# Scores of a head pair in one product: block-diagonal keys in a ring of two tiles

## The chip, the cores and the metric

The kernel runs on all 8 cores of one Trainium2 chip. Each core works alone: two cores share one of the four batch rows, compute the first attention of that row both, and split the 512 query rows of the second attention between them. The metric is the device time in microseconds of the slowest core, the median of several runs. Profiles are of the slowest core of one execution (here core 5).

## The reference

Four blocks, each followed by a residual sum and a layer norm, on x of shape (4, 512, 128), fp32: a scan mixer; six layers of windowed attention plus feed-forward (nearly all of the time); one full attention; one gated feed-forward. The change touches the windowed attention alone (16 heads of 64, windows of 32 queries that see their own 32 keys and the 32 before):

```python
def attn_layer(x, Wqkv, qs, ksc, Wo):            # called DEPTH = 6 times
    q, k, v = split_heads(x @ Wqkv)
    q = l2norm(q) * qs; k = l2norm(k) * ksc      # then both are rotated
    ...
    bk2, bv2 = look(bk), look(bv)                # 32 keys before + 32 own
    sim = einsum('bhwie,bhwje->bhwij', bq, bk2) * 8.0
    sim = where(mask, -max, sim)
    return einsum('bhwij,bhwje->bhwie', softmax(sim), bv2) @ Wo
```

## The kernel before

Channels stand on partitions for the residual stream; the 512 tokens are four tiles of 128. A slot `s` is one tile of one layer: 6 x 4 = 24 slots. The main loop has one iteration `p` per slot, and each engine's order in it is written by hand as a list of `at(stage, p - n, ...)`: one iteration holds the projection of slot p, the turning (transposing) of queries and keys and the scores of slot p-1, softmax and weighted values of slot p-2, output projection and feed-forward of slot p-3. Engines run in their own order and meet through semaphores alone; `claim` makes TensorE wait until the last reader of a PSUM bank is done.

One iteration on each engine, with the lines of the profile:

- TensorE: output projection (L415), turn keys (L355, two groups of four transposes), turn weights (L385) with `center` (L424) between, project (L347 to L349), `variance` (L429), project, weigh (L397, 32 products of 128x32 weights and 128 columns), gates (L438), turn queries (L355), project twice, values (L438), the mask (L369) and the scores (L375), turn the output (L405), project values twice, down (L451).
- ScalarE (ACT): `exponents` (L773), `split_x` (L727), `keep_turned` for the two key chunks (L769, PSUM to `kT`), `keep_probs` (L778) with `square_centered` (L746) between, `inverse_norms` (L739, L741), a square (L732), `deviation` (L701, L703, which makes `rstd`), a square, a table load (L690), gelu (L792), queries kept (L769), squares, a table load, roots, `keep_output` (L783), `keep_values` (L759).
- VectorE (DVE): `subtract_tops` (L1061, score minus the row's maximum, writes `probs`), sums, `scale_centered` (L1107, which needs ACT's `rstd` and makes `f_x`), four `rotate` (L1035), `scale_output` (L1077), `gate_values` (L1116), `tops` (L1050, needs the scores).
- GpSimd (POOL): rotary sums and scales (L1335, L1341), the low halves of the next layer's weights (L1315).

The scores of a slot: 8 head pairs x 4 windows x 2 heads = 64 products. A pair's two heads stand on partitions 0 to 63 and 64 to 127 of `qT` and `kT`, so each product uses half of the array's rows and a quarter of its columns, at `tile_position=(E * z, W * w)`; `kT` keeps a layer's four tiles with 32 zero columns ahead of them. Head z of pair j writes the columns `z * 512 + 64 * j` of the PSUM tensor `ps_s`; `subtract_tops` then writes them to `probs` in the order pair, head.

The profiler lists every fp32 product and its weight load as two records each: 3072 records of L375 are 24 x 64 products.

Of the kernel before, what the change touches and what calls it, by code (L numbers as in the profile page):

```python
# [26 lines left out]
ALU = mybir.AluOpType  # L27
ACT = mybir.ActivationFunctionType
# [3 lines left out]
B, T, C = 4, 512, 128  # L32
HALVES = CORES // B
P = 128
HC = C // 2
TILES = T // P
DEPTH, H, E, W = 6, 16, 64, 32
INNER = H * E
PAIRS = H // 2
# [4 lines left out]
CHUNK = 512  # L44
# [31 lines left out]
def program(nc, a, out):  # L76
    with ExitStack() as ctx:
        def sb(name, shape, dt=F32):
            return ctx.enter_context(nc.sbuf_tensor(name, shape, dt))
# [14 lines left out]
        xs_high, xs_low = sb("xs_high", [P, 2, P], F32R), sb("xs_low", [P, 2, P], F32R)  # L94
        products, qk, square = sb("products", [P, 4, 2, CHUNK]), sb("qk", [P, 4, CHUNK]), sb("square", [P, 4, CHUNK])
        norm2, rnorm = sb("norm2", [P, 2, 4, 8]), sb("rnorm", [P, 2, 4, 8])
        qT, kT = sb("qT", [P, PAIRS, P]), sb("kT", [P, PAIRS, W + T])
        v, v_block = sb("v", [P, 2, INNER]), sb("v_block", [P, 2, WINDOWS, INNER])
        top, probs = sb("top", [P, 2, H]), sb("probs", [P, 2, 2 * CHUNK])
        total, rtotal = sb("total", [P, 2, H]), sb("rtotal", [P, 2, H])  # L100
# [17 lines left out]
        here = QUERIES  # L118
# [2 lines left out]
        weights1 = spare[:, here:here + 8 * QUERIES].rearrange("p (u z n) -> p u z n", u=4, z=2)  # L121
        here += 8 * QUERIES
        sums1 = spare[:, here:here + 4 * QUERIES].rearrange("p (u z n) -> p u z n", u=2, z=2)
        late = kT[:, :, :].rearrange("p j n -> p (j n)")
        names = "y_sel x_sel q_norm0 q_norm1 q_sq0 q_sq1 r_total0 r_total1 c_mix c_cent c_sq c_rstd c_x c_past x_r x_k kk r_gate y2 c_out".split()
        L = {n: late[:, k * QUERIES:(k + 1) * QUERIES] for k, n in enumerate(names[:16])}
        late2 = qT[:, :, :].rearrange("p j n -> p (j n)")
# [6 lines left out]
        ps_s = ctx.enter_context(nc.psum_tensor("ps_s", [P, 2 * CHUNK], F32))  # L134
# [11 lines left out]
        bank_of, turn_bank, prob_bank, output_bank = ([bank[n] for n in uses] for uses in (PROJECTS, TURNS, PROBS, OUTPUTS))  # L146
# [13 lines left out]
        def many(name, n):  # L160
            return [sem(f"{name}{k}") for k in range(n)]
# [3 lines left out]
        squared, rotated, added, scaled, turned, kept = (many(n, 4) for n in ("squared", "rotated", "added", "scaled", "turned", "kept"))  # L165
        norm2_done, guarded, logged, rnorm_done, p_turned, p_kept, weighed, o_turned, o_kept, out_mm = (many(n, 2) for n in ("norm2_", "guarded", "logged", "rnorm", "p_turned", "p_kept", "weighed", "o_turned", "o_kept", "out_mm"))

        def heads(ap, e=E):
            return ap.rearrange("p (h e) -> p h e", e=e)
# [35 lines left out]
        def after(eng, semaphore, count):  # L205
            if count > 0:
                eng.wait_ge(semaphore, count)
# [5 lines left out]
        with nc.Block() as block:  # L213
# [90 lines left out]
            def _(pe):  # L304
                reader = {}

                def claim(name, semaphore, count):

                    if name in reader:
                        pe.wait_ge(*reader[name])  # L310
                    reader[name] = (semaphore, count)
                    return bank.get(name)
# [45 lines left out]
                def score(s, g):  # L358

                    t = s % TILES  # L360
                    pe.wait_ge(kept[g], s + 1)
                    pe.wait_ge(kept[2 + g], s + 1)
                    if g == 0:
                        claim("s", S["subtracted"], s + 1)
                        for w in range(WINDOWS):
                            k = 0 if t == 0 and w == 0 else 1
                            for z in range(2):
                                rows = slice(E * z, E * z + E)
                                nc.tensor.matmul(heads(ps_s[W * w:W * w + W, z * CHUNK:(z + 1) * CHUNK]), ident_bf[rows, E * z:E * z + W], mask[rows, k:k + 1, :].to_broadcast([E, PAIRS, 2 * W]),  # L369
                                                 start=True, stop=False, tile_position=(E * z, W * w), skip_group_check=True)  # L370
                    for pair in range(4 * g, 4 * g + 4):
                        for w in range(WINDOWS):
                            for z in range(2):
                                rows = slice(E * z, E * z + E)
                                last = nc.tensor.matmul(ps_s[W * w:W * w + W, z * CHUNK + E * pair:z * CHUNK + E * pair + 2 * W],  # L375
                                                        qT[rows, pair, W * w:W * w + W], kT[rows, pair, P * t + W * w:P * t + W * w + 2 * W],
                                                        start=False, stop=True, tile_position=(E * z, W * w), skip_group_check=True)
                    if g == 1:
                        last.then_inc(S["scored"], 1)

# [267 lines left out]
                for p in range(SLOTS + BEHIND):  # L648
# [23 lines left out]
                    in_last(key_norms2, p - 5, 0)  # L672
                    in_last(value_products, p - 5, 1)
                    at(score, p - 1, 0)
                    at(score, p - 1, 1)
                    in_last(key_norms2, p - 5, 1)
                    at(turn_output, p - 2, 0)
# [9 lines left out]
            def _(act):  # L687
# [73 lines left out]
                def keep_turned(s, c):  # L761
                    t, four = s % TILES, slice(4 * (c % 2), 4 * (c % 2) + 4)
                    act.wait_ge(turned[c], s + 1)

                    after(act, S["scored"], s if c < 2 else s - 2)
                    if s == 0:
                        act.wait_ge(S["set_up"], 9)
                    dst = qT[:, four, :] if c < 2 else kT[:, four, W + P * t:W + P * t + P]
                    nc.scalar.activation(dst, turn_bank[c].rearrange("p (k n) -> p k n", n=P), ACT.Copy).then_inc(kept[c], 1)  # L769

                def exponents(s):
                    act.wait_ge(S["subtracted"], s + 1)
# [144 lines left out]
                for p in range(SLOTS + BEHIND):  # L917
# [3 lines left out]
                    at(exponents, p - 2)  # L921
                    at(split_x, p)
                    at(keep_turned, p - 1, 2)
                    at(keep_turned, p - 1, 3)
                    at(keep_probs, p - 2, 0)
                    at(square_centered, p - 3)
# [6 lines left out]
                    at(gelu, p - 3)  # L933
                    split_next(p - 1, 5)
                    at(keep_turned, p - 1, 0)
                    at(square_chunk, p, 0)
                    split_next(p, 0)
# [21 lines left out]
            def _(dve):  # L959
# [92 lines left out]
                def subtract_tops(s):  # L1052

                    dve.wait_ge(S["top_done"], s + 1)
                    after(dve, p_turned[0], s - 1)
                    after(dve, p_turned[1], s - 1)
                    if s < 2:

                        dve.wait_ge(S["x_in_done"], TILES)
                    dst = probs[:, s % 2, :].rearrange("p (j z k) -> p z j k", z=2, k=2 * W)  # L1060
                    nc.vector.tensor_tensor(dst, ps_s[:, :].rearrange("p (z j k) -> p z j k", z=2, k=2 * W),  # L1061
                                            top[:, s % 2, :].rearrange("p (z j) -> p z j", z=2).unsqueeze(3).to_broadcast([P, 2, PAIRS, 2 * W]), ALU.subtract).then_inc(S["subtracted"], 1)

                def sum_weights(s):
                    dve.wait_ge(S["exp_done"], s + 1)
# [188 lines left out]
                mixer()  # L1254
                for p in range(SLOTS + BEHIND):
                    at(subtract_tops, p - 2)
                    at(add_feed_forward, p - 4)
                    in_last(key_mix, p - 4)
# [34 lines left out]
            def _(pool):  # L1293
                def set_up():
                    nc.gpsimd.memset(mean_w[:, :], 1.0 / C).then_inc(S["set_up"], 1)
                    nc.gpsimd.memset(xa[:, 0:1], 0.0).then_inc(S["set_up"], 1)
                    nc.gpsimd.memset(xf[:, 0:1], 0.0).then_inc(S["set_up"], 1)
                    nc.gpsimd.memset(normal[:, 0:1], 0.0).then_inc(S["set_up"], 1)
                    nc.gpsimd.memset(scaled_x[:, 0:1], 0.0).then_inc(S["set_up"], 1)
                    nc.gpsimd.memset(kT[:, :, 0:W], 0.0).then_inc(S["set_up"], 1)  # L1300
                    nc.gpsimd.memset(ones[:, :], 1.0).then_inc(S["set_up"], 1)
                    for k, value in enumerate(EPS):
                        last = nc.gpsimd.memset(eps[:, k:k + 1], value)
                    last.then_inc(S["set_up"], 1)
                    nc.gpsimd.memset(v_block[:, 0, :, :], 0.0).then_inc(S["set_up"], 1)
# [37 lines left out]
                def attention1():  # L1343

                    for u in range(PARTS - TILES):
# [8 lines left out]
                        nc.gpsimd.tensor_tensor(sums1[:, pair % 2, :, :], before, weights1[:, u % 4, :, :], ALU.add).then_inc(S["sum_done"], 1)  # L1354

                set_up()
                for c in range(6):
                    split_weights(0, c)
# [97 lines left out]
```

## Time and profile before

| | |
|---|---|
| median of 3 runs | 539.49 us (536.93 to 542.1) |
| the profiled execution | 540.06 us |
| its span, slowest core (5) | 538.2 us; the others from 530.1 |
| busy: PE / DVE / ACT / POOL | 486.3 / 418.1 / 422.5 / 310.0 us |
| busy weight loads | 404.7 us |
| instruction loads, queue 8 | 61 packets, 1.00 MB |
| main loop | about 41 to 450 us of the span |

Busy shares are means over stages. PE, DVE and ACT are each busy three quarters of the span or more, so a share says little on which one sets the end of a slot: that is read from who waits for whom.

### The profile page before, as it was taken

Reading aid. Unit: us, or ns where it says so; the run is one execution under the profiler, and the core shown is the slowest. Engines: PE = TensorE matmul, PEld = TensorE weight load, DVE = VectorE, ACT = ScalarE, POOL = GpSimd, SP = SyncE. Lnnn points to the kernel's source line nnn. Section 1 sums busy time; section 2 is a strip of 40 time slices with the busy share of each in tenths; the row PEclk is TensorE's granted clock in tenths of the full one; section 3 lists DMA queues with packets and bytes.
Section 4 is the critical chain, followed back from the end, with each engine's and each line's share of the span. In section 5 each row is a group of like instructions: output and inputs, shape, how many; then the busy total and the mean of one; then the engine's idle time right before and its main releaser. Section 6 shows DMA issues by size and latency. Waiting matters only on the chain. (4 is left out here: it accounts for less than half of the span.)

```text
span 538.2 us, 19042 instructions; the slowest of 8 cores (530.1 to 538.2 us)
## 1 busy us (share of the span) xinstructions
PE 486.3 (90%) x7480; PEld 404.7 (75%) x7480; DVE 418.1 (78%) x720; ACT 422.5 (79%) x910; POOL 310.0 (58%) x292
## 2 busy tenths in 40 slices
PE   4468899998999999999989998999999798969995
PEld 2346788997889898899978987888898777745554
DVE  3579899996999899999979998999899554443343
ACT  2345699885998889988878887998787676689995
POOL 5577597763878459766586764976655100006640
PEclk9989999998999999999989999999999999999999
DMA  8944312542345332444323543235431300000000
GB/s 172 242 137 118 111 41 71 131 85 93 74 123 149 89 106 68 114 149 130 84 63 100 150 98 104 69 104 150 121 99 46 92 2 2 0 1 1 1 2 11
DMA packets 28280, 47.09 MB, mean 87 GB/s; under 512 B 5152, under 2 KB 7072, under 8 KB 28192
## 3 DMA queue, kind: packets, MB, share of 16 engines
q1 hardware_dynamic: 28192, 45.87, 32.0%
q8 instruction: 61, 1.00, 0.8%
q14 instruction: 27, 0.22, 0.2%
HBM read 20.29 MB, written 0.13 MB: 38 GB/s over the span
## 5 line engine op out<-in xcount | busy, mean ns | idle before, releaser
L1341 POOL TENSOR_TENSOR qk<-qk,rnorm 128x512 f32<-128x512 f32 x96 | 98.4, 1044 | 103.4 <-ACT rnorm L741 103.4
L1335 POOL TENSOR_TENSOR qk<-products 128x512 f32<-128x512 f32 x96 | 122.0, 1281 | 14.3 <-DVE products L1035 14.2
L1035 DVE TENSOR_TENSOR products<-ps_gg,table 128x1024 f32<-128x1024 f32 x72 | 85.5, 1213 | 0.0
L690 ACT ACT_TABLE_LOAD x53 | 68.0, 1283 | 1.7 <-PEq L1450 0.7
L1354 POOL TENSOR_TENSOR v_block<-v_block 128x514 f32<-128x514 f32 x21 | 24.3, 1156 | 76.0 <-ACT v_block L865 74.8
L1041 DVE TENSOR_REDUCE norm<-square 128x8 f32<-128x512 f32 x96 | 65.0, 678 | 0.7
L1315 POOL TENSOR_TENSOR w_split<-raw,w_split 128x512 fp32r<-128x512 f32 x36 | 46.1, 1284 | 14.1 <-ACT w_split L714 14.1
L347 PE MATMUL ps_gg<-w_split,xs_high 128*128 128x512 f32 x96 | 43.3, 451 | 5.9 <-DVE products L1035 4.6
L732 ACT ACTIVATE square<-ps_gg 128x512 f32<-128x512 f32 x72 | 42.8, 594 | 7.2 <-PE ps_gg L349 7.1
L397 PE MATMUL ps_s<-v_block,pT 128*32 128x128 f32 x1536 | 47.1, 274 | 0.0
L415 PE MATMUL ps_f<-oT,tail 128*128 128x128 f32 x384 | 46.8, 275 | 0.0
L397 PEld LDWEIGHTS ps_s<-v_block,pT 128*32 128x32 f32 x1536 | 40.4, 110 | 8.4 <-issue 8.1
L375 PE MATMUL ps_s<-kT,qT 64*32 64x64 f32 x3072 | 37.7, 223 | 8.9 <-issue 8.9
L415 PEld LDWEIGHTS ps_f<-oT,tail 128*128 128x128 f32 x384 | 44.9, 192 | 0.1
L375 PEld LDWEIGHTS ps_s<-kT,qT 64*32 64x32 f32 x3072 | 36.1, 105 | 11.4 <-issue 9.9
L438 PE MATMUL ps_f<-f_x,tail 128*128 128x128 f32 (+3 forms) x288 | 42.1, 282 | 0.3 <-DVE f_x L1107 0.3
L438 PEld LDWEIGHTS ps_f<-f_x,tail 128*128 128x128 f32 (+1 forms) x288 | 35.6, 178 | 6.9 <-issue 4.6
L783 ACT ACTIVATE oT<-ps_gg 128x512 f32<-128x512 f32 x48 | 26.6, 593 | 17.1 <-PE ps_gg L405 17.1
L349 PE MATMUL ps_gg<-w_split,xs_low 128*128 128x512 f32 x96 | 38.5, 401 | 0.0
L348 PE MATMUL ps_gg<-w_split,xs_high 128*128 128x512 f32 x96 | 38.5, 401 | 0.0
L773 ACT ACTIVATE probs<-probs 128x1024 f32<-128x1024 f32 x24 | 25.4, 1057 | 16.0 <-DVE probs L1061 15.9
L1035 DVE TENSOR_TENSOR products<-ps_o,table 128x1024 f32<-128x1024 f32 x24 | 29.2, 1215 | 4.1 <-ACT square L732 4.1
(232 smaller groups left out, 1205.3 us busy)
## 6 DMA issues: line engine op xcount, KB each, us to landing
v_block<-v SPq DMA_DIRECT2D x144, 128.0 KB, 2.4
raw<-in_wqkv SPq DMA_DIRECT2D x42, 256.0 KB, 4.1
tail<-in_tail SPq DMA_DIRECT2D x24, 272.0 KB, 4.2
v_block<-v SPq DMA_DIRECT2D x84, 64.0 KB, 2.0
v_block<-v_block SPq DMA_DIRECT2D x2, 512.0 KB, 10.6
qks<-in_qks SPq DMA_DIRECT2D x6, 128.0 KB, 4.0
tail<-in_last SPq DMA_DIRECT2D x4, 176.0 KB, 2.7
rope<-in_rope SPq DMA_DIRECT2D x1, 512.0 KB, 7.8
```

Of the source, the lines that this page charges most:

```text
L347: nc.tensor.matmul(g, xs_high[:, s % 2, :], weights(s, 0)[:, part], start=True, stop=False)
L375: last = nc.tensor.matmul(ps_s[W * w:W * w + W, z * CHUNK + E * pair:z * CHUNK + E * pair + 2 * W], qT[rows, pair, W * w:W * w + W], kT[ro ...
L397: last = nc.tensor.matmul(heads(ps_s[W * w:W * w + W, P * pair:P * pair + P]), pT[:, pair, W * w:W * w + W], values[:, w, pair, :, :], sta ...
L415: last = nc.tensor.matmul(bank["f0"][:, 0:P], wo[:, pair * C:(pair + 1) * C], oT[:, pair, :], start=(pair == 0), stop=(pair == PAIRS - 1))
L438: last = nc.tensor.matmul(f[0:size, j * HCOLS:j * HCOLS + n], w1[:, lo + j * P:lo + j * P + size], f_x[:, 0:n], start=True, stop=True, ski ...
L690: nc.scalar.preload_act_table_set(name)
L732: nc.scalar.activation(square[:, c, :], bank_of[c], ACT.Square).then_inc(squared[c], 1)
L1035: nc.vector.tensor_tensor(products[:, c, :, :].rearrange("p k (h e) -> p k h e", e=E), heads(bank_of[c]).unsqueeze(1).to_broadcast([P, 2, ...
L1041: nc.vector.tensor_reduce(norm2[:, s % 2, c, :], heads(square[:, c, :]), AX_X, ALU.add).then_inc(norm2_done[c // 2], 1)
L1315: nc.gpsimd.tensor_tensor(w_split[:, 1, part].bitcast(F32R), raw[:, part], w_split[:, 0, part], ALU.subtract).then_inc(w_low[c], 1)
L1335: nc.gpsimd.tensor_tensor(split(qk[:, c, :]), split(products[:, c, 0, :]), split(products[:, c, 1, :])[:, :, ::-1, :], ALU.add).then_inc(a ...
L1341: nc.gpsimd.tensor_tensor(part, part, rnorm[:, s % 2, c, :].unsqueeze(2).to_broadcast([P, 8, E]), ALU.mult).then_inc(scaled[c], 1)
```

## The change

`kT` becomes a flat tensor that holds `k_block`, of the form [128, 8 pairs, 2, 256]: for each pair, head 0's keys stand on partitions 0 to 63 of block z = 0, head 1's on partitions 64 to 127 of block z = 1, and the other two quarters are zero, set once at the start. Its 256 columns are a ring of two tiles. One product then takes all 128 rows of `qT` for a pair and a window (32 weight columns) against 2 x 64 columns of `k_block`, and writes both heads' 64 scores side by side, in the order pair, head. `keep_turned` needs two copies of 64 partitions where it had one of 128. `subtract_tops` loses its change of order. The tensor that is zeroed at the start has 4096 columns in place of 256.

```diff
-        qT, kT = sb("qT", [P, PAIRS, P]), sb("kT", [P, PAIRS, W + T])
+        qT, kT = sb("qT", [P, PAIRS, P]), sb("kT", [P, PAIRS * (W + T)])
+        k_block = kT[:, 0:4 * PAIRS * P].rearrange("p (j z n) -> p j z n", j=PAIRS, z=2)
...
                     for pair in range(4 * g, 4 * g + 4):
                         for w in range(WINDOWS):
-                            for z in range(2):
-                                rows = slice(E * z, E * z + E)
-                                last = nc.tensor.matmul(ps_s[W * w:W * w + W, z * CHUNK + E * pair:z * CHUNK + E * pair + 2 * W],
-                                                        qT[rows, pair, W * w:W * w + W], kT[rows, pair, P * t + W * w:P * t + W * w + 2 * W],
-                                                        start=False, stop=True, tile_position=(E * z, W * w), skip_group_check=True)
+                            at_key = P * (t % 2) + W * (w - 1)
+                            if at_key < 0:
+                                keys = k_block[:, pair, :, :].rearrange("p z (s n) -> p z s n", n=W)[:, :, 7::-7, :]
+                            else:
+                                keys = k_block[:, pair, :, at_key:at_key + 2 * W].rearrange("p z (s n) -> p z s n", n=W)
+                            last = nc.tensor.matmul(ps_s[W * w:W * w + W, P * pair:P * pair + P].rearrange("p (z s n) -> p z s n", z=2, s=2), qT[:, pair, W * w:W * w + W], keys,
+                                                    start=False, stop=True, tile_position=(0, W * w), skip_group_check=True)
...
-                    after(act, S["scored"], s if c < 2 else s - 2)
+                    after(act, S["scored"], s)
...
-                    dst = qT[:, four, :] if c < 2 else kT[:, four, W + P * t:W + P * t + P]
-                    nc.scalar.activation(dst, turn_bank[c].rearrange("p (k n) -> p k n", n=P), ACT.Copy).then_inc(kept[c], 1)
+                    src, here = turn_bank[c].rearrange("p (k n) -> p k n", n=P), P * (t % 2)
+                    if c < 2:
+                        nc.scalar.activation(qT[:, four, :], src, ACT.Copy).then_inc(kept[c], 1)
+                    else:
+                        for z in range(2):
+                            rows = slice(E * z, E * z + E)
+                            last = nc.scalar.activation(k_block[rows, four, z, here:here + P], src[rows, :, :], ACT.Copy)
+                        last.then_inc(kept[c], 1)
...
-                    dst = probs[:, s % 2, :].rearrange("p (j z k) -> p z j k", z=2, k=2 * W)
-                    nc.vector.tensor_tensor(dst, ps_s[:, :].rearrange("p (z j k) -> p z j k", z=2, k=2 * W),
-                                            top[:, s % 2, :].rearrange("p (z j) -> p z j", z=2).unsqueeze(3).to_broadcast([P, 2, PAIRS, 2 * W]), ALU.subtract).then_inc(S["subtracted"], 1)
+                    nc.vector.tensor_tensor(heads(probs[:, s % 2, :]), heads(ps_s[:, :]), top[:, s % 2, :].unsqueeze(2).to_broadcast([P, H, E]), ALU.subtract).then_inc(S["subtracted"], 1)
...
-                    nc.gpsimd.memset(kT[:, :, 0:W], 0.0).then_inc(S["set_up"], 1)
+                    nc.gpsimd.memset(k_block[:, :, :, :], 0.0).then_inc(S["set_up"], 1)
```

What stands in ACT's program from the exponents of a slot to the statistics behind them, in the kernel before (`probs` is `exponents`, `kT` is `keep_turned` of keys, `pT` is `keep_probs`, `cent` is `square_centered`):

```order
L773 ACTIVATE probs<-probs 128x1024
L727 ACTIVATE xs_high<-xa 128x128
L769 ACTIVATE kT<-ps_o 128x4x128
L769 ACTIVATE kT<-ps_gg 128x4x128
L778 ACTIVATE pT<-ps_gg 128x512
L746 ACTIVATE cent<-ps_f 128x128
```

The same place in the changed kernel, whose line numbers are a few higher:

```order
L782 ACTIVATE probs<-probs 128x1024
L730 ACTIVATE xs_high<-xa 128x128
L777 ACTIVATE kT<-ps_o 64x4x128 x2
L777 ACTIVATE kT<-ps_gg 64x4x128 x2
L787 ACTIVATE pT<-ps_gg 128x512
L749 ACTIVATE cent<-ps_f 128x128
```

Nothing changes its place; each of the two copies of keys has become two.

TensorE's program around the scores in the kernel before (`f_x,tail` are the products of `values_of`, `o_rows` the turned output):

```order
L438 MATMUL ps_f<-f_x,tail 85x128
L369 MATMUL ps_s<-mask,ident_bf 32x512 x8
L375 MATMUL ps_s<-kT,qT 32x64 x64
L405 MATMUL ps_gg<-ident,o_rows 128x128 x8
L347 MATMUL ps_o<-w_split,xs_high 128x512
```

And in the changed kernel:

```order
L441 MATMUL ps_f<-f_x,tail 85x128
L370 MATMUL ps_s<-mask,ident_bf 32x512 x8
L379 MATMUL ps_s<-kT,qT 32x128 x32
L408 MATMUL ps_gg<-ident,o_rows 128x128 x8
L348 MATMUL ps_o<-w_split,xs_high 128x512
```

The order is the same; 64 products of 64 columns have become 32 of 128.

## Rows read from the trace of the kernel before

**Rows 1.** The page: its first line.

```profile
span 538.2 us, 19042 instructions; the slowest of 8 cores (530.1 to 538.2 us)
```

**Rows 2.** Timeline of DVE: start us, us, line, operation, [wait before].

```profile
60.62 1.23 DVE L1061 TENSOR_TENSOR probs<-ps_s,top 128x1024 f32<-128x1024 f32 x1
...
196.07 1.23 DVE L1061 TENSOR_TENSOR probs<-ps_s,top 128x1024 f32<-128x1024 f32 x1
...
212.87 1.22 DVE L1061 TENSOR_TENSOR probs<-ps_s,top 128x1024 f32<-128x1024 f32 x1
...
219.02 0.35 DVE L1107 SCALAR_TENSOR_TENSOR f_x<-ps_f,cols,rstd 128x128 f32<-128x128 f32 x1 [0.41 <-ACT rstd L703]
...
229.44 1.22 DVE L1061 TENSOR_TENSOR probs<-ps_s,top 128x1024 f32<-128x1024 f32 x1
...
260.74 1.22 DVE L1061 TENSOR_TENSOR probs<-ps_s,top 128x1024 f32<-128x1024 f32 x1
...
412.46 1.23 DVE L1061 TENSOR_TENSOR probs<-ps_s,top 128x1024 f32<-128x1024 f32 x1
```

**Rows 3.** Timeline of ACT from the exponents of a slot on.

```profile
214.12 1.06 ACT L773 ACTIVATE probs<-probs 128x1024 f32<-128x1024 f32 x1 [0.89 <-DVE probs L1061]
...
215.32 0.60 ACT L769 ACTIVATE kT<-ps_o 128x512 f32<-128x512 f32 x1
215.82 0.59 ACT L769 ACTIVATE kT<-ps_gg 128x512 f32<-128x512 f32 x1
216.29 0.61 ACT L778 ACTIVATE pT<-ps_gg 128x512 f32<-128x512 f32 x1
216.77 0.30 ACT L746 ACTIVATE cent<-ps_f 128x128 f32<-128x128 f32 x1
```

**Rows 4.** Timeline of PE: a slot that waits at L405, and one that waits nowhere.

```profile
226.52 1.06 PE L405 MATMUL ps_gg<-ident,o_rows 128*128 128x128 f32 x8 [0.57 <-DVE products L1035]
...
247.05 0.60 PE L355 MATMUL ps_o<-ident,qk 128*128 128x128 f32 x4
...
249.72 0.38 PE L429 MATMUL ps_f<-cent,mean_w 128*128 128x128 f32 x2
...
250.73 1.96 PE L397 MATMUL ps_s<-v_block,pT 128*32 128x128 f32 x64
...
256.40 0.41 PE L369 MATMUL ps_s<-mask,ident_bf 64*32 64x512 bf16 x8
256.63 1.50 PE L375 MATMUL ps_s<-kT,qT 64*32 64x64 f32 x128
258.06 1.09 PE L405 MATMUL ps_gg<-ident,o_rows 128*128 128x128 f32 x8
...
262.84 0.60 PE L355 MATMUL ps_o<-ident,qk 128*128 128x128 f32 x4
```

**Rows 5.** Groups by line, shapes apart: busy us, mean ns of one.

```profile
L792 ACT ACTIVATE gate<-ps_f,hidden_bias 128x128 f32<-128x128 f32 x48 | 15.0, 363 | 11.3 <-PE ps_f L438 10.0 <-issue 1.0 <-DVE hidden_bias L1091 0.2
L792 ACT ACTIVATE gate<-ps_f,hidden_bias 85x128 f32<-85x128 f32 x24 | 8.6, 357 | 0.0
```

**Rows 6.** Timeline of PE: the rest of one slot's scores, behind a wait.

```profile
275.72 0.44 PE L375 MATMUL ps_s<-kT,qT 64*32 64x64 f32 x27 [1.83 <-issue]
```

**Rows 7.** DMA queues from 273.2 to 275.8: packets, MB, share of 16 engines.

```profile
q8 instruction: 1, 0.02, 2.2%
```

**Rows 8.** Waits of PEld by line: us in all, times, longest us.

```profile
PEld ps_s L375 <- issue: 9.9, 6, 2.7
PEld ps_s L397 <- issue: 8.1, 22, 0.4
```

**Rows 9.** Busy by stretch: PE, PEld, DVE, ACT, POOL; granted clock, DMA share, GB/s.

```profile
276.00:279.50 3.50, 3.50 (x34) 2.93 (x15) 3.04 (x5) 2.20 (x4) 3.50 (x4) 0.63 0.02 5
```

**Rows 10.** Timeline of POOL at the start.

```profile
1.45 3.51 POOL L1305 MEMSET v_block<- 128x4096 f32 x1
10.01 1.28 POOL L1315 TENSOR_TENSOR w_split<-raw,w_split 128x512 fp32r<-128x512 f32 x1 [5.05 <-ACT w_split L714]
```

More of the change, by code:

```diff
@@ L123, in program @@
         sums1 = spare[:, here:here + 4 * QUERIES].rearrange("p (u z n) -> p u z n", u=2, z=2)
-        late = kT[:, :, :].rearrange("p j n -> p (j n)")
+        k_block = kT[:, 0:4 * PAIRS * P].rearrange("p (j z n) -> p j z n", j=PAIRS, z=2)
+        late = kT
         names = "y_sel x_sel q_norm0 q_norm1 q_sq0 q_sq1 r_total0 r_total1 c_mix c_cent c_sq c_rstd c_x c_past x_r x_k kk r_gate y2 c_out".split()
```

## The prediction

> **What bounds the kernel now.** I read the time from slot to slot first, then, in one slot, who waits for whom, then the slots that were longer than their neighbours.
>
> The start of the subtraction (L1061) is a good clock, as it runs once a slot. From 60.62 to 412.46 lie 21 slots in 351.84 us [rows 2], 16.75 each. Between 196.07 and 260.74 lie four neighbours, one of each tile, in 64.67 us [rows 2]: 16.80, 16.57, and 31.30 for two, so 16.17 a slot. At that pace 21 slots take 339.5 us, so 12.3 us of the 351.8 went elsewhere.
>
> What sets 16.57: the subtraction that starts at 212.87 ends at 214.09; ACT, which waited 0.89 for it, starts the exponents at 214.12 [rows 3] and then runs without a gap through the copies of keys, `pT`, `cent` and the roots; DVE starts `f_x` at 219.02 after waiting 0.41 for ACT's `rstd`, and works without a wait until the next subtraction at 229.44 [rows 2]. So the slot is a closed ring: 4.93 us of ACT, 11.64 of DVE. TensorE is the one that waits in it, 0.57 us at L405 [rows 4], directly behind the scores.
>
> The two short slots (15.65 each) are set by TensorE: there L405 waits for nothing [rows 4]. From L429 at 249.72 to the end of the next first turning of keys (262.84 + 0.60) are 13.72 us, and from the end of that turning (247.05 + 0.60) to L429 2.07: a ring of 15.79.
>
> The 12.3 us: in the middle of some slots' scores TensorE stands still and waits for nothing that the profile names: 1.83 us before 275.72 [rows 6], and at L375's weight loads six times, 9.9 us in all [rows 8]. In the stretch around that wait one DMA packet moved in the whole core, one instruction load of queue 8 [rows 7]. I read these as waits for instructions: 64 products are 256 records of product and load in 1.50 us [rows 4], and queue 8's packets hold about as many each (1.00 MB in 61 packets, for 14,960 records). The weigh step, 128 records in 1.96 us [rows 4], never waited over 0.4 [rows 8]. Behind a long stall the granted clock is low, 0.63 of full speed from 276.0 to 279.5 [rows 9], between the levels 1.2 and 2.4 GHz, so the stall costs more than its own length.
>
> **The change part by part.**
>
> *Copies of keys, the dear part.* Two copies more a slot, inside ACT's part of the ring. Starts of its copies follow each other by 0.50 and 0.47 us [rows 3]. Does half the partitions cost half? A gelu on 85 partitions takes 357 ns, on 128 it takes 363 [rows 5], so no: bounds 0 (if rows counted) and 1.0; I take 0.97. Nothing covers it: ACT has no gap between the exponents and `rstd`, and DVE already waits there. Late next are `pT` and `cent` (so L429 and the weigh step), then `f_x`, and by it the whole DVE part. ACT's idle time, 0.89 [rows 3], lies ahead of the exponents, inside the wait for the subtraction, and can't be used.
>
> *The scores.* The new product is the weigh step's form, 128 rows, 32 columns, 128 moving, 32 a slot: 1.96 us against 1.50 [rows 4], so +0.46. The masks use half-row tiles; now the first score product is 0.23 behind the first mask, which take 0.41 [rows 4], and the overlap may be lost: 0 to 0.18, I take 0.1. Together +0.56, TensorE. The Trainium skill (TensorEngine Tiling (Array Packing), Theoretical Speedup) allots up to 2x to a small dimension of 64 or less; giving up row tiling would by it double the step, +1.50 in place of +0.46. The same page (Key Properties) says that a change of tiling mode drains the engine, which would put the mask at the full 0.18.
>
> *Instruction waits.* With 128 records in about 2 us the score step becomes like the weigh step, and there are 3072 records fewer, a fifth. I take all 12.3 us as regained; bounds 6 (half) and 12.3.
>
> *The rest at nothing.* The subtraction loses a permutation, but its 1.22 [rows 2] is for 1024 elements either way. Keys now also wait for the scores of the slot before; these come ahead of that turning in TensorE's own order, so the turning that ACT waits for anyway covers it. The zeroing of 4096 columns costs 3.51 as `v_block`'s does [rows 10], ahead of it; POOL next works at 10.01, after a wait of 5.05 [rows 10], so it ends at about 8.4, covered; without that cover it would cost 3.2 once. No DMA is added or moved.
>
> *The sum, by rings.* DVE's ring: 16.57 + 0.97 = 17.54; for its neighbour (16.80, part of it a wait for TensorE that goes) about 17.4. TensorE's ring: L429 needs `cent`, which ended 1.75 us after the first key copy started (215.32 to 217.07) [rows 3], with the copies 2.72, with hand-overs 2.79; that is now over the 2.07 of TensorE's own work, so ACT joins the ring: 2.79 + 13.72 + 0.56 = 17.07. The two short slots were DVE's at 15.5 to 15.8; with 0.97 that is 16.5 to 16.8, so 17.07 decides. Four slots: 17.54 + 17.4 + 2 x 17.07 = 69.1, against 64.67: +4.4, 1.1 a slot. Over 21 slots +23.3, less 12.3: +11.0. At the ends a slot or two more pay 1 each, and the last slot's score stall goes: 0. From 540.06 that gives 551.1. This execution is 0.6 above the median of the runs, so 550.5 for the median; the reported core is the slowest, and cores that lost less to stalls (the fastest spans 530.1 [rows 1]) regain less, which puts it up a little: **551 us**.
>
> **The rivals.**
>
> 1. *Faster: the copies are hidden.* If two half copies cost what one did, DVE's slots stay at 16.6, TensorE's ring is 2.07 + 13.72 + 0.56 = 16.35, four slots 65.9, +6.4 over 21, less 12.3: 534, and 531 if the scores' overlap and the wait at L405 absorb most of the rest. It needs the copies under about 0.4 us together for a gain. For it: L405's wait of 0.57 hides the longer scores in half the slots. Against it: rows 5, and ACT's unbroken run [rows 3].
> 2. *About the same: DVE's ring alone counts.* If TensorE catches up in the short slots, because the copies of one chunk let it go on with the other, four slots are 2 x 17.5 + 2 x 16.6 = 68.2, +18.5 less 12.3, and 1 to 2 off at the ends: 544 to 546. Against it: L429 stands behind `cent`, on which both copies weigh.
> 3. *Stalls stay.* If the waits are not tied to the density of the records, nothing is regained: 551 + 12 = 563. Against it: the weigh step hardly waits [rows 8].
> 4. *The scores double.* With +1.50 and the mask's 0.18 on top TensorE's ring is 2.79 + 13.72 + 1.68 = 18.2 and sets every slot: 72.8 in four, +42.7 less 12.3: 570. By the Trainium skill's rule on row tiling above it would come out so; against it stands the same form measured at 1.96 [rows 4].
>
> **How the numbers follow.** Forecast 0.71, rival 1 0.08, rival 2 0.12, rival 3 0.05, rival 4 0.04. About 1% (5.4 us) is what a measurement of this kernel tells from no change: 534.1 to 544.9. The forecast's own range: the mask's overlap (0 to 0.18 over the ten or eleven short slots, 2 us), stalls regained by half to all (6 us), both on the dear side, and on the cheap side short slots partly set by DVE (up to 5 us): 545 to 559. Rival 2 reaches to 544; with a little of its spread, 543 to 560 leaves out most of rivals 1, 3 and 4, 0.2 in all. Faster by over 1%: most of rival 1, 0.06. Within: the rest of it, part of rival 2, the forecast's low edge, 0.13. Slower: 0.81.
>
> **What would show it.** Copies: L777, 96 of them at 0.59, and about 1.9 us from the first to `pT`, DVE's wait for `rstd` at L1107 near 1.4 in place of 0.41. Scores: one group of 64 records in about 1.96, no idle time by "issue" in it, about 49 packets on queue 8. TensorE: a new wait for `cent` ahead of L432 of some 0.7. Slots: 17.0 to 17.6 each, none of 19. It is wrong if half copies are shorter than 0.4 us, if `f_x` starts under 5.5 us after the subtraction, or if the scores of a slot still break off.

## The result, and the profile after

The changed kernel takes 567.39 us (median of 4 runs, 567.17 to 569.01) where the kernel before takes 539.69 beside it: 1.0522 times as long, interval 1.0491 to 1.0552. It is slower, as forecast, but by 28 us in place of 11, and outside the range. Only executions are compared in which no group of cores ran at a clearly lower granted clock than the rest; where one alone is left, no ratio is given.

The page of the profiled execution (567.34 us), its first line and the line on the queue that loads instructions, which answer to [rows 1, 7]:

```profile
span 565.6 us, 16022 instructions; the slowest of 8 cores (559.9 to 565.6 us)
...
q8 instruction: 49, 0.80, 0.6%
```

DVE's timeline, as in [rows 2] (the subtraction is now L1069, `f_x` L1114):

```profile
62.36 1.23 DVE L1069 TENSOR_TENSOR probs<-ps_s,top 128x1024 f32<-128x1024 f32 x1
...
223.05 1.22 DVE L1069 TENSOR_TENSOR probs<-ps_s,top 128x1024 f32<-128x1024 f32 x1
...
230.70 0.35 DVE L1114 SCALAR_TENSOR_TENSOR f_x<-ps_f,cols,rstd 128x128 f32<-128x128 f32 x1 [1.88 <-ACT rstd L706]
...
240.99 1.22 DVE L1069 TENSOR_TENSOR probs<-ps_s,top 128x1024 f32<-128x1024 f32 x1
...
257.98 1.22 DVE L1069 TENSOR_TENSOR probs<-ps_s,top 128x1024 f32<-128x1024 f32 x1
...
260.70 0.59 DVE L1089 TENSOR_TENSOR xf<-ps_f,xa 64x128 f32<-64x128 f32 x2 [0.88 <-PE ps_f L418]
...
275.66 1.23 DVE L1069 TENSOR_TENSOR probs<-ps_s,top 128x1024 f32<-128x1024 f32 x1
...
294.22 1.22 DVE L1069 TENSOR_TENSOR probs<-ps_s,top 128x1024 f32<-128x1024 f32 x1
...
436.07 1.23 DVE L1069 TENSOR_TENSOR probs<-ps_s,top 128x1024 f32<-128x1024 f32 x1
```

The 21 slots between the first and the last row take 373.71 us against 351.84. The four from 223.05 on take 17.94, 16.99, 17.68 and 18.56, 71.17 together, where the prediction had 69.1 and the kernel before 64.67. From the end of the subtraction (224.27) to `f_x` are 6.43 us, 1.50 more than the 4.93 of before; from `f_x` to the next end, 11.51, 0.13 less than the 11.64.

One more wait has grown, DVE's for TensorE's output projection (L1089, L418). The short slots of before are 15.52 and 15.78 us long, and in the second, which starts at 244.96, that wait (L1082, L415) was 0.44; in the slot that answers to it, from 257.98 on, it is 0.88:

```profile
244.96 1.23 DVE L1061 TENSOR_TENSOR probs<-ps_s,top 128x1024 f32<-128x1024 f32 x1
...
247.25 0.59 DVE L1082 TENSOR_TENSOR xf<-ps_f,xa 64x128 f32<-64x128 f32 x2 [0.44 <-PE ps_f L415]
```

ACT's timeline, the place of [rows 3]; a row with x2 holds the two halves of one chunk:

```profile
224.31 1.06 ACT L782 ACTIVATE probs<-probs 128x1024 f32<-128x1024 f32 x1 [0.92 <-DVE probs L1069]
...
225.53 1.20 ACT L777 ACTIVATE kT<-ps_o 64x512 f32<-64x512 f32 x2
226.75 1.20 ACT L777 ACTIVATE kT<-ps_gg 64x512 f32<-64x512 f32 x2
227.97 0.60 ACT L787 ACTIVATE pT<-ps_gg 128x512 f32<-128x512 f32 x1
228.47 0.27 ACT L749 ACTIVATE cent<-ps_f 128x128 f32<-128x128 f32 x1
```

From the first copy of keys to `pT` are 2.44 us, where before they were 0.97 [rows 3]: **+1.47 a slot, not +0.97**. The halves last what a whole copy lasts (L777: 96 at 592 ns), but they no longer overlap: two take 1.20 and the next row starts 1.22 after the first one's start.

TensorE's timeline, as in [rows 4]:

```profile
228.79 0.49 PE L432 MATMUL ps_f<-cent,mean_w 128*128 128x128 f32 x2 [0.99 <-ACT cent L749]
...
253.50 0.41 PE L370 MATMUL ps_s<-mask,ident_bf 64*32 64x512 bf16 x8
253.84 1.96 PE L379 MATMUL ps_s<-kT,qT 128*32 128x128 f32 x64
255.73 1.09 PE L408 MATMUL ps_gg<-ident,o_rows 128*128 128x128 f32 x8
```

The waits of the weight loads, of TensorE and of DVE (us in all, times, longest), as in [rows 8]:

```profile
PEld ps_s L379 <- issue: 5.5, 24, 0.2
...
PE ps_f L432 <- ACT cent L749: 22.6, 23, 1.8
...
DVE f_x L1114 <- ACT rstd L706: 43.2, 24, 1.9
```

The scores never break off for more than 0.2 us, where before it was up to 2.7. TensorE now waits for `cent` in 23 slots, and DVE's wait for `rstd` has grown from 10.8 us in all to 43.2.

### The profile page after: what moved, and what is told of

It reads as the page before. It is cut to its first block and busy times, and to the rows that moved or that the text cites. A ratio compares the mean times of both kernels' runs of the same rounds, so it can differ in the third digit from the quotient of the medians.

```text
span 565.6 us, 16022 instructions; the slowest of 8 cores (559.9 to 565.6 us)
## 1 busy us (share of the span) xinstructions
PE 505.7 (89%) x5944; PEld 409.5 (72%) x5944; DVE 416.7 (74%) x720; ACT 456.6 (81%) x958; POOL 313.2 (55%) x292
## 5 line engine op out<-in xcount | busy, mean ns | idle before, releaser
L400 PE MATMUL ps_s<-v_block,pT 128*32 128x128 f32 x1536 | 48.4, 279 | 0.0
L379 PE MATMUL ps_s<-kT,qT 128*32 128x128 f32 x1536 | 46.9, 274 | 0.0
L418 PE MATMUL ps_f<-oT,tail 128*128 128x128 f32 x384 | 46.8, 275 | 0.0
L418 PEld LDWEIGHTS ps_f<-oT,tail 128*128 128x128 f32 x384 | 44.9, 192 | 0.1
L379 PEld LDWEIGHTS ps_s<-kT,qT 128*32 128x32 f32 x1536 | 40.5, 110 | 5.5 <-issue 5.5
L1114 DVE SCALAR_TENSOR_TENSOR f_x<-ps_f,cols,rstd 128x128 f32<-128x128 f32 x24 | 8.4, 351 | 43.2 <-ACT rstd L706 43.2
```

Of the source, the lines that this page charges most:

```text
L379: last = nc.tensor.matmul(ps_s[W * w:W * w + W, P * pair:P * pair + P].rearrange("p (z s n) -> p z s n", z=2, s=2), qT[:, pair, W * w:W * ...
L400: last = nc.tensor.matmul(heads(ps_s[W * w:W * w + W, P * pair:P * pair + P]), pT[:, pair, W * w:W * w + W], values[:, w, pair, :, :], sta ...
L418: last = nc.tensor.matmul(bank["f0"][:, 0:P], wo[:, pair * C:(pair + 1) * C], oT[:, pair, :], start=(pair == 0), stop=(pair == PAIRS - 1))
```

## The experiments

Each time stands with its ratio to the kernel before, run beside it, and the interval. The medians of the kernel before run from 539.5 to 542.4 us beside these runs, so between runs the ratios are the better measure.

**1. Copies over whole rows, masked.**

```diff
-                            rows = slice(E * z, E * z + E)
-                            last = nc.scalar.activation(k_block[rows, four, z, here:here + P], src[rows, :, :], ACT.Copy)
+                            last = nc.scalar.activation(k_block[:, four, z, here:here + P], src, ACT.Copy, scale=pair_ones[:, E * z:E * z + 1])
```

> The changed kernel, its four key copies a slot made over all 128 partitions: each is multiplied on the way by a column of ones and zeros (64 of each), which writes the zeros of the block-diagonal form anew. The result is the same; only the height of the copies differs. Theory 1, the pitch of 0.60 us is that of a copy over 64 partitions, which does not overlap the next instruction: the pitch falls to 0.48 to 0.50, four copies to the first copy of probabilities take about 1.97 us in place of 2.44, each slot is some 0.47 shorter, 24 slots 11 us: 556 us (552 to 560), about what the prediction said. Theory 2, two copies out of one bank, or into the strided blocks, are as slow at any height: pitch 0.60 or more, 565 to 570 us. Theory 3, ScalarE's copies do not set the end at all: the pitch falls, but the time stays at 565 to 569.

565.73 us, one execution, so without a ratio. ACT's timeline of the profiled core:

```profile
225.82 1.27 ACT L776 ACTIVATE kT<-ps_o,pair_ones 128x512 f32<-128x512 f32 x2
226.97 1.27 ACT L776 ACTIVATE kT<-ps_gg,pair_ones 128x512 f32<-128x512 f32 x2
228.12 0.61 ACT L786 ACTIVATE pT<-ps_gg 128x512 f32<-128x512 f32 x1
```

The overlap is back (two last 1.27, the next starts 1.15 after), but each copy with a scale from a column takes about 690 ns in place of 592, which eats most of it: four to `pT` in 2.30. The pitch fell, only to 0.57, not to the 0.48 to 0.50 of theory 1, and the run can't tell its theories apart. The Trainium skill (ScalarE: Activation LUTs, What ACT_TABLE_LOAD costs) adds about 93 ns for such a pointer operand and has successive activations overlap by about 93; this trace agrees with both (98 more, 0.12 of overlap).

**2. The copies alone**, in the kernel before with its scores.

```diff
-                    nc.scalar.activation(dst, turn_bank[c].rearrange("p (k n) -> p k n", n=P), ACT.Copy).then_inc(kept[c], 1)
+                    src = turn_bank[c].rearrange("p (k n) -> p k n", n=P)
+                    for rows in ((slice(0, P),) if c < 2 else (slice(0, E), slice(E, P))):
+                        last = nc.scalar.activation(dst[rows, :, :], src[rows, :, :], ACT.Copy)
+                    last.then_inc(kept[c], 1)
```

> The kernel before, its 64 score products and its key layout kept, with each of the two key copies a slot made as two copies of 64 partitions: the copies of the change alone. Theory 1, the copies carry the whole loss: 2 more instructions and +1.47 us a slot on the ring that sets the end, 24 slots 35 us at most, less what is hidden where TensorE is the bound: 560 to 575 us, with the stalls within the scores still there at some slots. Rival, the products carry it: 540 to 547 us.

569.39 us, 1.0507 (1.0445 to 1.0569): as dear as the whole change. Its waits:

```profile
PEld ps_s L375 <- issue: 8.1, 7, 1.9
...
DVE f_x L1110 <- ACT rstd L703: 43.1, 24, 1.9
```

The stalls in the scores are still there and the time is that of the changed kernel: with ACT this late the new scores can't be told from the old ones by the time. The trace tells them apart. Its 21 slots, counted as in [rows 2], take 373.38 us; four neighbours without a stall take 70.20, as between these two rows:

```profile
242.46 1.23 DVE L1064 TENSOR_TENSOR probs<-ps_s,top 128x1024 f32<-128x1024 f32 x1
...
312.66 1.23 DVE L1064 TENSOR_TENSOR probs<-ps_s,top 128x1024 f32<-128x1024 f32 x1
```

At that pace 21 slots take 368.6, so the stalls cost 4.8 us here and not 12.3. The changed kernel has no stalls, but its four slots take 71.17: 0.97 more, 5.1 over 21. The two cancel.

**3. The product alone.**

```diff
-                        for z in range(2):
-                            rows = slice(E * z, E * z + E)
-                            last = nc.scalar.activation(k_block[rows, four, z, here:here + P], src[rows, :, :], ACT.Copy)
+                        last = nc.scalar.activation(k_block[:, four, 0, here:here + P], src, ACT.Copy)
```

> The changed kernel with one copy of 128 partitions for each key chunk, as before, in place of two halves: both heads' keys go into the first block and the second stays zero, so the scores are those of the two heads' sum and of nothing (this part of the computation is changed). The products, the mask and the subtraction are those of the change. Theory 1, the copies carry the loss and the products are worth what the stalls were: 528 to 536 us, faster than before by 1 to 2%, no stall in the scores. Rival, the products carry the loss: 555 us or more.

538.27 us, 0.9942 (0.9921 to 0.9964): faster, by 0.6% and not by 1 to 2. The busy time of four slots (span, PE, PEld, DVE, ACT, POOL, granted clock, DMA share, GB/s), and a wait:

```profile
195.20:261.40 66.20, 65.99 (x898) 58.11 (x898) 60.88 (x102) 56.97 (x118) 46.61 (x43) 1.00 0.42 106
```

```profile
DVE f_x L1112 <- ACT rstd L706: 9.9, 23, 1.9
```

TensorE is busy in 65.99 of 66.20 us and hardly waits. What the new scores cost it is read most directly from the first mask to the end of the scores: 1.73 us before (256.40 to 258.13, [rows 4]), 2.30 in the changed kernel (253.50 to 255.80), so 0.57 more, as forecast (+0.56). The busy time of four slots agrees roughly: it was 63.72 us in the four neighbours of [rows 2], 2.27 less. It is a soft measure, as the same work counts as 67.14 in the changed kernel's four slots.

The 21 slots take 348.29 us against 351.84, so 3.6 of the 12.3 are left. A part of the rest is a new wait, not the scores: POOL waits for the load of the next layer's rotary scales,

```profile
POOL table L1333 <- DMA qks<-in_qks: 9.1, 4, 2.7
```

where before it waited 0.4 us. Behind such a wait one slot is about 1 us longer than its like; four slots clear of them, from 78.59 to 144.02, take 65.43.

**4. The scores spread out**, in the kernel before: another way to take the stalls away.

```diff
-                    at(values_of, p - 3)
...
                     at(score, p - 1, 0)
+                    at(values_of, p - 3)
+                    at(project, p, 4)
                     at(score, p - 1, 1)
...
-                    at(project, p, 4)
```

> The kernel before with TensorE's order changed and nothing else: first half of the scores, the values of the feed forward, the projection of chunk 4, second half of the scores. If the stalls come from 128 small matmuls and as many weight loads in 1.5 us, which is faster than the instruction queue's packets land (about 2.5 us), then 1.7 us of few, long matmuls between the halves take most of them away without any new copy: 527 to 534 us, and fewer than 3 of the 24 slots with a stall of over 0.5 us in the scores. Rival, the stalls move with the block boundaries to other places: 536 to 541 us. Second rival, the later end of the second half (0.95 us later) makes VectorE wait for the scores: 540 to 548.

557.84 us, 1.0315 (1.0264 to 1.0366): outside all three. Two rows on what went wrong (waits of ACT; TensorE's timeline in one slot):

```profile
ACT oT L783 <- PE ps_gg L405: 40.6, 25, 3.1
```

```profile
284.24 0.46 PE L375 MATMUL ps_s<-kT,qT 64*32 64x64 f32 x31 [1.73 <-issue]
```

The stalls became shorter and did not go, and the turned output behind the scores came later: ACT waits 40.6 us for it where it waited 17.1, and DVE 19.3 us for the output projection of the next slot (12.7 before). The second rival had the wrong waiter: `tops` waits 5.0 us in all (3.7 before), the output path far more. DVE also waits 20.1 us for the moved values of the feed-forward (L438; 1.0 before), and POOL 11.0 for the rotary scales. Which of these sets the time was not separated.

**5. Whole rows without the mask, and 6. all copies on partitions 0 to 63.** First the edit of 5, then that of 6:

```diff
-                            last = nc.scalar.activation(k_block[rows, four, z, here:here + P], src[rows, :, :], ACT.Copy)
+                            last = nc.scalar.activation(k_block[:, four, z, here:here + P], src, ACT.Copy)
...
-                            rows = slice(E * z, E * z + E)
+                            rows = slice(0, E)
```

> The changed kernel with its four key copies a slot over all 128 partitions and without the multiplication that the first experiment had: both blocks then hold both heads' keys, so the scores are sums over two heads (this part of the computation is changed); every instruction's place and every wait are those of the change. Theory 1, height sets the pitch: 0.48 to 0.50 us each, four copies to the first copy of probabilities in 1.97 us, 0.47 less than the change. The first experiment gave back 1.6 us for 0.14 us a slot, about half of 24 times that; by the same share 0.47 a slot gives 6 to 11: 556 to 561 us. Rival, the copies' dearness lies in their place between the exponents and the probabilities and not in their pitch: 564 to 568.

> The changed kernel with all four key copies a slot on partitions 0 to 63 (the upper head's keys stay zero, so this part of the computation is changed). If it is the half height that loses the overlap, the pitch stays 0.60 and the time 565 to 570. If it is the change of the first partition from one copy to the next, the pitch within the four falls to about 0.49, 556 to 562 us, and only the last copy's distance to the first copy of probabilities stays at 0.62.

Run 5: 557.36 us, 1.0274 (1.0226 to 1.0322). Run 6: 555.60, one execution, so without a ratio. ACT's timeline, of run 5 and of run 6:

```profile
239.52 1.09 ACT L776 ACTIVATE kT<-ps_o 128x512 f32<-128x512 f32 x2
240.49 1.09 ACT L776 ACTIVATE kT<-ps_gg 128x512 f32<-128x512 f32 x2
241.45 0.63 ACT L786 ACTIVATE pT<-ps_gg 128x512 f32<-128x512 f32 x1
```

```profile
238.66 1.07 ACT L777 ACTIVATE kT<-ps_o 64x512 f32<-64x512 f32 x2
239.63 1.07 ACT L777 ACTIVATE kT<-ps_gg 64x512 f32<-64x512 f32 x2
240.58 0.60 ACT L787 ACTIVATE pT<-ps_gg 128x512 f32<-128x512 f32 x1
```

Four copies to `pT` take 1.93 and 1.92 us: the forecast's pitch, 0.48. So 64 partitions are no dearer than 128; what loses 0.12 us is an instruction that starts on another partition than the one before it. (Source and destination change together in these copies, so which of the two matters is not shown. Run 6's expectation left one loss, at the first `pT`; that one starts on partition 0 like the copies, and the loss is gone too.) And run 5 is the prediction's own case: 1.93 where it had 1.94, and its four slots are

```profile
219.58 1.23 DVE L1068 TENSOR_TENSOR probs<-ps_s,top 128x1024 f32<-128x1024 f32 x1
...
237.04 1.23 DVE L1068 TENSOR_TENSOR probs<-ps_s,top 128x1024 f32<-128x1024 f32 x1
...
253.56 1.22 DVE L1068 TENSOR_TENSOR probs<-ps_s,top 128x1024 f32<-128x1024 f32 x1
...
270.77 1.23 DVE L1068 TENSOR_TENSOR probs<-ps_s,top 128x1024 f32<-128x1024 f32 x1
...
288.90 1.22 DVE L1068 TENSOR_TENSOR probs<-ps_s,top 128x1024 f32<-128x1024 f32 x1
```

69.32 us against the 69.1 of the sum. Its waits for `rstd` come to 32.1 us, 1.34 a slot, where the prediction had 1.4.

**7 and 8. One chunk's copies moved** behind the squares of chunk 3, in the changed kernel and in the one before:

```diff
-                    at(keep_turned, p - 1, 3)
...
                     at(square_chunk, p, 3)
+                    at(keep_turned, p - 1, 3)
```

> The changed kernel with the two copies of key chunk 3 moved on ScalarE from between the exponents and the probabilities to behind the squares of chunk 3, just ahead of the table load for the gates; the bank that they read is next wanted by the projection of chunk 0, some 6 us later. Nothing else changes. Theory 1, the copies cost because they stand between the subtraction and the deviation: that stretch falls from 6.4 to 5.2 us, and the slots come down towards those of the products alone (16.4 on average), 24 times up to 1.2: 538 to 548 us. Rival, ScalarE's total work is the bound: the time stays at 563 to 570. Second rival, the later gates and queries make a new wait: 550 to 562.

> The kernel before with its one copy of key chunk 3 moved in the same way. Where that stretch of ScalarE sets the end it is 0.49 us shorter; where TensorE is without a pause it gives nothing. Theory 1: 24 times 0.49 at most, half of it with TensorE close behind: 530 to 537 us. Rival, TensorE and the stalls in the scores set nearly all of it: 538 to 542.

Run 7: 546.19 us, 1.0066 (1.0036 to 1.0097), so 21 us off the change, 25 by the ratios, with the same copies at the same pitch; DVE waits 13.0 us for `rstd` in place of 43.2. Run 8: 542.17, 0.9989 (0.9956 to 1.0023): nothing, so the rival holds there. The copies' price is their place between the exponents and the statistics, not ACT's total work. Before the change a shorter stretch there gains nothing: DVE waits 2.2 us less for `rstd` (8.6 in all) and 5.2 more for TensorE's output projection (L415, 17.9).

**9. The halves regrouped.** Both lower halves, then both upper ones:

```diff
+                    act.wait_ge(turned[2], s + 1)
+                    act.wait_ge(turned[3], s + 1)
...
+                    for z in range(2):
+                        rows = slice(E * z, E * z + E)
+                        for c in (2, 3):
```

> The changed kernel with its four key copies of a slot in another order: the lower halves of both chunks, then the upper halves of both, so that the first partition changes twice a slot (0 to 64, and 64 to 0 at the first copy of probabilities) and not four times; same work, same result. Theory 1, ScalarE loses the overlap, some 0.12 us, only where an instruction starts on another partition than the one before: two of four losses go, 0.24 us a slot, at the share of the whole-row copies (10 us for 0.47) 5 us: 561 to 564. Against it: the first copy now waits for the turning of both chunks, 0.4 us later where TensorE is the late one, and this may take the gain back: 566 to 570. Rival, the half height loses the overlap: 567 to 570.

574.74 us, 1.0626 (1.0590 to 1.0661): slower still. ACT's timeline and TensorE's behind it:

```profile
229.02 0.59 ACT L793 ACTIVATE kT<-ps_o 64x512 f32<-64x512 f32 x1 [0.47 <-PE ps_o L356]
229.51 0.58 ACT L793 ACTIVATE kT<-ps_gg 64x512 f32<-64x512 f32 x1
230.10 0.59 ACT L793 ACTIVATE kT<-ps_o 64x512 f32<-64x512 f32 x1
230.60 0.58 ACT L793 ACTIVATE kT<-ps_gg 64x512 f32<-64x512 f32 x1
231.21 0.60 ACT L804 ACTIVATE pT<-ps_gg 128x512 f32<-128x512 f32 x1
```

```profile
230.84 0.48 PE L348 MATMUL ps_o<-w_split,xs_high 128*128 128x512 f32 x1 [0.81 <-ACT kT L793]
```

The mechanism is plain in the starts: 0.49 and 0.50 where the partition stays, 0.59 and 0.61 where it changes, 2.19 in all in place of 2.44. But the first copy waits 0.47 for the turning of the second chunk, and the bank of the first is free only after the third copy, so TensorE's next projection waits 0.81. With its wait the stretch is 2.66, 0.22 longer than in the changed kernel: the order loses more than the overlap gives, and the time lies above all three forecasts.

**10 to 12. The layout by DMA.** ACT copies as in the kernel before, into a flat buffer; two DMAs a slot lay the halves into the ring, ahead of the second half of the values' DMAs. Run 11 also issues the next layer's rotary scales two slots earlier; run 12 does only that, in the kernel before.

```diff
+                    sp.wait_ge(kept[2], s + 1)
+                    sp.wait_ge(kept[3], s + 1)
+                    after(sp, S["scored"], s)
+                    for z in range(2):
+                        rows = slice(E * z, E * z + E)
+                        sp.dma_start(k_block[rows, :, z, here:here + P], k_flat[rows, :, :]).then_inc(k_in, 16)
...
+                        after(act, k_in, 32 * s)
+                        nc.scalar.activation(k_flat[:, four, :], src, ACT.Copy).then_inc(kept[c], 1)
...
+                    if t == 1 and 1 <= i < DEPTH - 1:
+                        sp.wait_ge(S["table_done"], TILES * i)
+                        scales(i + 1)
```

> The changed kernel with ScalarE's key copies as before (one of 128 partitions for each chunk, into a flat buffer), and two DMAs a slot of 256 KB each that lay its two halves into the block-diagonal ring; the scores wait for the DMAs. Same result. If only ScalarE's time and first partitions made the copies dear, this comes to what the products alone had: 536 to 540 us, at or a little under the kernel before (541 to 542), no stall in the scores. Rival, the DMAs land later than the scores are due (the copies end some 7 us ahead of them; two transfers in pieces of 512 B, after five for the values) or hold up the weights behind them: 545 to 560.

> The kernel that lays its keys out by DMA, with the load of the next layer's rotary scales issued two slots earlier in the program of the DMA queue (it waits there for the tables of the layer before, long made). Same result. In the kernel that it changes GpSimd waited 16.6 us for that load, four times up to 5.2, and the last tile's slots of a layer took 18.1 us where the products alone had 16.7. Theory, only that load is late: 16.6 us of waits go, four slots shorter by 1.4 us and more, 546 less 6: 538 to 541 us, at or just under the kernel before (542). Rival, the weights behind the key DMAs or the landing of the key DMAs are late too: 543 to 547.

> The kernel before with the load of the next layer's rotary scales issued two slots earlier and nothing else: how much of the run beside it is due to that alone. There GpSimd waited 0.4 us in all for that load, so nothing should change: 540 to 543 us. Rival, it is late on cores other than the profiled one: 536 to 539.

Run 10: 546.03 us, 1.0091 (1.0062 to 1.0120). The key DMAs were nearly always in time (TensorE waited for them twice, 2.1 us in all), but the load of the scales, queued behind them, was not (POOL's waits, and its timeline in a layer's last tile):

```profile
POOL table L1347 <- DMA qks<-in_qks: 16.6, 4, 5.2
```

```profile
145.18 0.73 POOL L1347 TENSOR_TENSOR table<-rope,qks 128x256 f32<-128x256 f32 x1 [5.25 <-DMA qks<-in_qks]
```

Run 11: **536.25 us, 0.9942 (0.9918 to 0.9966)**, the fastest of all and below the 538 to 541 expected. Run 12: 539.61, 0.9986 (0.9959 to 1.0014), no change, so the early load alone is not what makes run 11 faster than the kernel before. Run 11's four slots by busy time, columns as in run 3:

```profile
227.40:293.30 65.90, 65.71 (x898) 58.02 (x898) 60.79 (x102) 56.90 (x119) 46.58 (x43) 1.00 0.55 138
```

TensorE is busy in all but 0.2 us of four slots, and 65.90 us is close to the 65.43 of run 3 without a late load: nearly all that the product form gives is had. That more would need shorter work on TensorE is my reading; no run tests it.

## Why the prediction was wrong, point by point

- **Copies of keys, +0.97 a slot: the step that failed.** The duration (0.59) and the place were right; the mis-sized term is the distance between starts. The prediction took 0.50 and 0.47 from whole-row copies [rows 3] for copies that change their first partition each time; these follow each other at 0.61, so four cost +1.47. Runs 5 and 6 gave the forecast's distance back and took 10 and 12 us off (run 5 by the ratios 13). Rows 5, by which the prediction took half the partitions to cost as much as all, all start on partition 0 and could not show it. The span grew by 27.4 us and not by the forecast's 11.0. Of these 16.4 us 10.9 fall to the 21 slots (71.17 in four in place of 69.1), and half a microsecond more in each comes to 10.5.
- **Ends, 0: also missed**, by the other 5.5. The 21 slots explain 21.9 of the 27.4 us by which the span grew; the start to the first row gave 1.7 and what follows the last row 3.8. Of these 5.5, two slots just outside the rows hold 3.55: the one ahead of the first row takes 15.14 in place of 13.66, the one behind the last 18.41 in place of 16.34, though the stall in its scores went, as forecast. The prediction had 1 for each and set that stall against them. The other 2 us lie before the first and behind the last subtraction; I did not trace them.
- **Scores, +0.56:** right for TensorE. 1.96 in one group, the first score 0.34 behind the first mask (0.23 before), 0.57 more in all. The Trainium skill's rule that a dimension of 64 may give up to 2x (TensorEngine Tiling (Array Packing), Theoretical Speedup) did not bind: 1.50 to 1.96. Rival 4 falls.
- **Instruction waits, 12.3 us regained:** the waits went, in every slot, with 49 packets; rival 3 falls. As arithmetic the term holds: 21 slots at 1.63 more (71.17 less 64.67, by four) are 34.1, less 12.3 is 21.8, measured 21.9. But it is not 12.3 us beside copies this dear: run 2 has the copies and keeps the stalls, and there they cost 4.8.
- **The sum by rings:** near in total, but not slot by slot. With the forecast's distance (run 5) four slots are 69.32 against 69.1, but 17.46, 16.52, 17.21 and 18.13 where the prediction had 17.54, 17.07, 17.07 and 17.4. Errors of 0.55 and 0.73 cancel, which is luck. The short slot that had been 15.52 is not set by TensorE's ring: it grew by the copies alone, by 1.00 in run 5 and to 16.99 with +1.47. The 16.80 slot was to lose a wait for TensorE. That wait, DVE's for the output projection (L415, now L418), was 0.56 and became 0.86; in the 15.78 slot it went from 0.44 to 0.88. With it and +1.47 these two come to 18.57 and 17.69, measured 18.56 and 17.68; DVE's ring of the fourth is 16.57 + 1.47 = 18.04, measured 17.94. Most signs named ahead appeared, and larger: the wait for `rstd` 1.88 in place of 1.4, the one for `cent` 0.99 in place of 0.7. The slots, named as 17.0 to 17.6, go up to 18.56.
- **Rival 1 (copies hidden)** falls by run 2. Its sum, 534 with hidden copies, can be held against run 3: 538, with the late load in it. **Rival 2** falls: four slots are 71.17 and, with the forecast's distance, 69.32, not its 68.2, and L432 waits in every slot; it was right that DVE's ring sets one of the short slots. The 570 of rival 4 lies closest to the result, for a cause that L379's 1.96 us exclude.

## What to carry to other kernels

On ScalarE count the distance between starts and not the duration, and take it from a pair of instructions that begin on the same partitions as yours will: two halves of a tile, done in turn, lost the overlap at each step. Ask next what a copy stands in front of: the same copies cost 21 us or more less when one pair of them moved out of the stretch on which VectorE waits. And when a layout is handed to DMA queues, look at what stands behind the new transfers: here a load for which the kernel before had hardly waited cost more than the layout had won. Part of that wait (9.1 of 16.6 us) was there without the transfers, in run 3.

## What the runs showed of the hardware

- ACT's copies of 512 columns overlap the next instruction by about 0.1 us when both start on the same partition, at 64 or at 128 partitions (runs 5 and 6), and not at all when the first partition goes from 0 to 64 or back (the change, runs 2 and 9). The 93 ns of overlap that the Trainium skill gives (ScalarE: Activation LUTs, What ACT_TABLE_LOAD costs) fit the first case alone; for the second the measurement decides.
- TensorE, as I read it, can run out of instructions: 256 records in 1.50 us [rows 4] stalled by up to 2.7 us, 128 records in 1.96 us by no more than 0.4 [rows 8]. In the trace of the kernel before, all six breaks end 2.2 to 2.6 us after a packet of queue 8 began to move, the one before 275.72 as the packet of [rows 7] had begun at 273.4. The Trainium skill (Runtime: NRT & Kernel Launch, Instruction fetch mechanics) has blocks of 16 KiB or 256 instructions, which the 1.00 MB in 61 packets agree with, and calls their loading mostly hidden, which these rows do not bear out.
